# Four more embedding features looked up on TensorE instead of gathered, in a one-core recommendation tower

## The chip, the core and the metric

The kernel runs on one core of one Trainium2 chip. A core has a matrix engine (TensorE, "PE" in the profile, with its weight loads as "PEld"), a vector engine (VectorE, "DVE"), a scalar engine (ScalarE, "ACT"), a general engine that also issues gathers (GpSimd, "POOL"), and a queue engine that issues plain transfers (SyncE, "SP"). They run their own instruction streams and wait for each other by semaphores. The metric is the device time of one launch in microseconds.

## The reference

For each of 2048 samples, 26 features are looked up, each in its own table of rows of 128 numbers. Together with the sample's dense vector they make 27 vectors. All products of two of them go, with the dense vector, through three layers:

```
e = stack([tbl_f[ids[:, f]] for f in range(26)], axis=1)      # 2048 x 26 x 128
sd = einsum('bfd,bd->bf', e, dense)                           # 26 products with the dense vector
ss = einsum('bfd,bgd->bfg', e, e); pairs = ss[:, iu, ju]      # 325 products of two features
z = concatenate([dense, sd, pairs], axis=1)
h = concatenate([z, dense], axis=1)                           # 607 columns
h = maximum(h @ W_top1 + b_top1, 0)                           # 512
h = maximum(h @ W_top2 + b_top2, 0)                           # 256
y = h @ W_top3                                                # 1
```

Everything is fp32. One table has 125000 rows, nine have 12500, four have 1250, and twelve have 1000.

## The kernel before, in words

The samples go in 8 chunks of 256 (m), each in two halves of 128 (q). A feature reaches TensorE in one of two ways. **Gathered** features: POOL starts, per half and feature, one indirect DMA (line 262) that brings 128 rows into `rows[q]`; TensorE turns each with an identity matrix (`transposes`, line 638) into a bank of `psT`, four vectors to a bank, and ScalarE copies the bank into `vec` (line 405). The dense vector comes by a plain DMA and is turned with them. **Looked-up** features, seven with 1000 rows (`SMALL`): their tables lie in SBUF, split at the start into a high and a low part that the fast fp32r format holds exactly (`table_hi` by a ScalarE copy, `table_lo` by a VectorE subtraction, line 520). For a look-up VectorE compares the ids (`wanted`, copied to all partitions by SP) with row numbers, and so writes one-hot columns (line 542), 8 instructions of 256 elements for a feature; TensorE multiplies table pieces with them (`look_up`, line 619), 16 matmuls for a feature. The one-hots have two buffers of four pieces.

The 27 vectors of a sample stand side by side in `vec`. TensorE multiplies each sample's vectors with themselves (line 652, 32 samples to a batch), VectorE and ScalarE copy alternate batches into `gram`, SP stores `gram` to DRAM in four DMAs (line 348) and loads the products back in six (line 369) as `pairs`, where a row is a product and a column a sample. The first layer (lines 678 and 684) reads `pairs` and the dense vector, which it finds in `vec` with a stride. The second layer (line 703) runs in fp32r as three products of high and low halves, for which VectorE makes a low half of the hidden values (line 565). The third is line 709.

The work of chunk m on TensorE (`step`) is mixed by hand: in the first half the look-ups for chunk m+1, transposes for the second half of chunk m, and products of chunk m; in the second half look-ups and transposes for chunk m+1, the layers of chunk m-1, and products. A step has four places in each half. Steps 2 to 5 run in a loop of two steps, the last step (`last_step`) is written out by itself. `psT` has two banks, filled in one numbered order (`t_fill`, `small_fill`); a fill waits until the fill two earlier was copied away. POOL refills `rows[q]` group by group once the transposes have read it.

In the start, seven tables come through staging space in `gram`, and the look-ups of chunk 0 run feature by feature as the tables come in.

Of the kernel before, what the change touches and what calls it, by code (L numbers as in the profile page):

```python
# [4 lines left out]
FEATURES = 26  # L5
SMALL_ROWS = 1000
SMALL = 7
# [27 lines left out]
def dlrm_tower(nc: bass.Bass, dense, ids, small_ids, tables, w_pairs, w_top1, b_top1, w_top2, b_top2, w_top3, out):  # L35
# [6 lines left out]

# [4 lines left out]
    B, D = dense.shape  # L58
# [9 lines left out]
    Q = CHUNK // P  # L68
    S = 4

    E = 1
    STRIPS = S // E
    STRIP = P // STRIPS
    USED = (STRIPS - 1) * STRIP + E * V
    GROUPS = CHUNK // S
    SUBGROUPS = P // S
    BATCH = 8
# [3 lines left out]
    HALF = KS // 2  # L83
# [7 lines left out]
    NT = len(TGROUPS)  # L91
    NPAIRS = (SMALL + 1) // 2
    FIRST_SMALLS = SMALL - SMALL // 2

    QUARTERS = [[0], [1], [2], list(range(3, NT))]

    T_PLACE, PAIR_PLACE, HALF_FILLS = [], [], 0
    for h, ts in enumerate(QUARTERS):
        if h % 2 == 1:
            PAIR_PLACE.append(HALF_FILLS)  # L100
            HALF_FILLS += 1
        for t in ts:
            T_PLACE.append(HALF_FILLS)
            HALF_FILLS += 1
    MLP_FILLS = 4

    START_T = [[t for t in (2 * pair, 2 * pair + 1) if t < NT] for pair in range(NPAIRS)]
    START_PAIR = [pair + sum(len(ts) for ts in START_T[:pair]) for pair in range(NPAIRS)]

    def t_fill(m, q, t):  # L110

        if isinstance(m, int) and m == 0 and q == 0:
            return START_PAIR[t // 2] + 1 + t % 2
        alone = isinstance(m, int) and m == NCHUNK - 1 and q == 1
        return NPAIRS + NT + HALF_FILLS * (Q * m + q - 1) + (t if alone else T_PLACE[t])

    def looked_up(q, h):

        i = BATCHES * q + h
        return i if SMALL == Q * BATCHES or i < SMALL - 1 else {Q * BATCHES - 1: SMALL - 1}.get(i)  # L120

    def small_fill(m, pair):

        if isinstance(m, int) and m == 0:
            return START_PAIR[pair]
        return NPAIRS + NT + HALF_FILLS * (Q * (m - 1) + pair // 2) + PAIR_PLACE[pair % 2]

    def standing(m, u):

        return m if isinstance(m, int) else 2 + u  # L130

    def late(m, q):


        return isinstance(m, int) and m == NCHUNK - 2 and q == 1

    def following(m, u, q):

        if q + 1 < Q:
            return m, u, q + 1  # L140
        return None if isinstance(m, int) and m == NCHUNK - 1 else (m + 1, 1 - u, 0)

# [4 lines left out]
    with ctx:  # L147
# [6 lines left out]
        def sem(name):  # L154
            return ctx.enter_context(nc.semaphore(name))

        SLOTS = 2 * Q
        index = sb("index", [P, SLOTS, FEATURES], i32)
        rows = [sb(f"rows{n}", [P, (G + 1) * D]) for n in range(Q)]
        vec = [sb(f"vec{u}", [D, CHUNK * V]) for u in range(2)]  # L160
        gram = [sb(f"gram{u}", [P, 2, W, GROUPS]) for u in range(2)]
# [5 lines left out]
        wanted = sb("wanted", [P, SMALL, CHUNK], i32)  # L167
        row_of = sb("row_of", [P, KS])
        onehot = sb("onehot", [KP, 2, HALF, CHUNK], fp32r)
# [3 lines left out]
        w2_hi = sb("w2_hi", [P, J1, H2], fp32r)  # L173
        w2_lo = sb("w2_lo", [P, J1, H2], fp32r)
        b2 = sb("b2", [P, J2])
        w3 = sb("w3", [P, J2])
        hid1_hi = sb("hid1_hi", [P, J1, CHUNK], fp32r)
        hid1_lo = sb("hid1_lo", [P, J1, CHUNK], fp32r)
        hid2 = sb("hid2", [P, J2, CHUNK])
        y = hid2[0:1, 0, :]  # L180

        STAGES = 4
        RAW = KS * D
        staged = [gram[n // 2][:, :, :, :].rearrange("p e v n -> p (e v n)")[:, n % 2 * RAW:(n % 2 + 1) * RAW]
                  for n in range(STAGES)]
        w2_raw = staged[(SMALL + 1) % STAGES].rearrange("p (t n) -> p t n", t=J1)
        w1a, w1b = staged[SMALL % STAGES][:, 0:H1], staged[SMALL % STAGES][:, H1:2 * H1]

        psT = [pb(f"psT{i}", [P, 512]) for i in range(2)]
        psG = [pb(f"psG{i}", [P, 2, 512]) for i in range(2)]  # L190
# [3 lines left out]
        constants_ready = sem("constants_ready")  # L194
        w_loaded = sem("w_loaded")
        wd_ready = sem("wd_ready")
        w2_hi_ready = sem("w2_hi_ready")
        w2_ready = sem("w2_ready")
# [5 lines left out]
        wanted_ready = [sem(f"wanted_ready{i}") for i in range(2)]  # L204
# [4 lines left out]
        index_ready = [sem(f"index_ready{n}") for n in range(SLOTS)]  # L209
# [4 lines left out]
        products_clear = sem("products_clear")  # L214
        gram_full = [sem(f"gram_full{i}") for i in range(2)]
        gram_copied = [sem(f"gram_copied{i}") for i in range(2)]
# [4 lines left out]
        hid1_split = sem("hid1_split")  # L221
        y_stored = sem("y_stored")

        G_IN = BATCHES // 2
# [3 lines left out]
        def layer1(m, h):  # L228


            return psG[h][:, 0, :].rearrange("p (k n) -> p k n", k=2) if isinstance(m, int) and m == NCHUNK - 1 else psM[h]
# [3 lines left out]
        def over_chunks(eng, step, last_step=None):  # L235

            for u in range(2):
                step(u, u, u == 0, False)
            with eng.Fori(1, NCHUNK // 2 - 1) as c:
                for u in range(2):  # L240
                    step(2 * c + u, u, False, False)
            step(NCHUNK - 2, 0, False, False)
            if last_step:
                last_step(NCHUNK - 1, 1)
            else:
                step(NCHUNK - 1, 1, False, True)

        @block.gpsimd
        def _(pool):
# [17 lines left out]
            def step(m, u, first, last):  # L267
                for q in range(Q):
                    gather(m, u, q)
# [8 lines left out]
            over_chunks(pool, step)  # L278

        @block.sync  # L280
        def _(sp):
# [8 lines left out]
            def load_wanted(m, i):  # L290
# [519 lines left out]
```

## Time and profile before

| | |
|---|---|
| time, median of 3 runs | 423.02 us (421.53 to 423.67) |
| profiled execution | 423.88 us, its span 422.1 us |
| POOL busy | 292.1 us, 69% of the span |
| TensorE busy | 334.8 us, 79% |
| VectorE busy | 178.6 us, 42% |
| ScalarE busy | 165.6 us, 39% |
| mean granted clock of TensorE | 0.923 |

The span runs from the first to the last instruction. TensorE's matmuls overlap, so its busy time does not say how much of its peak is used; how long a group of matmuls takes is read from the starts of one group and the next. POOL's gathers are recorded with the time of their issue, not of their transfer.

### The profile page before, as it was taken

How to read it: one execution, taken by the hardware profiler on the slowest of the kernel's cores; microseconds unless marked ns; L12 is line 12 of the kernel's file. 1: busy time of each engine (PE TensorE's matmuls, PEld its weight loads, DVE VectorE, ACT ScalarE, POOL GpSimd, SP SyncE). 2: the span in 40 equal slices, each digit the busy share in tenths (PEclk: the TensorE clock that was granted, in tenths of full speed). 3: DMA queues.
4: the chain of work that ended last, by engine and by line, in shares of the span. 5: the costliest groups of instructions: out<-in, count | busy, mean ns of one | idle time of the engine just before them, and what ended most of it. 6: DMA issues, size and time to landing. Idle time of an engine off the chain costs nothing.

```text
span 422.1 us, 13650 instructions
## 1 busy us (share of the span) xinstructions
PE 334.8 (79%) x5824; PEld 284.4 (67%) x5824; DVE 178.6 (42%) x508; ACT 165.6 (39%) x226; POOL 292.1 (69%) x312
## 2 busy tenths in 40 slices
PE   0477588873999858997599688998899859868797
PEld 0366587762787746886488586888688747646685
DVE  1669665563235631366215273356335712310101
ACT  1265244641345431445133344454445423443112
POOL 6777777777777777777777777777777777774000
PEclk9989798998899968999789899999999969997699
DMA  5996544357223443254423635245724431343200
GB/s 89 244 232 176 150 103 112 91 139 131 61 57 100 123 109 92 55 120 130 113 58 64 141 107 107 57 97 129 138 55 102 126 90 55 81 133 74 54 17 0
DMA packets 53611, 43.39 MB, mean 103 GB/s; under 512 B 34312, under 2 KB 47207, under 8 KB 53554
## 3 DMA queue, kind: packets, MB, share of 16 engines
q1 hardware_dynamic: 43810, 22.59, 25.9%
q0 software_dynamic: 9728, 19.94, 16.7%
q8 instruction: 47, 0.77, 0.8%
q14 instruction: 10, 0.08, 0.1%
q10 hardware_dynamic: 16, 0.01, 0.0%
HBM read 36.76 MB, written 5.76 MB: 101 GB/s over the span
## 4 chain that ended last, share of the span: by engine, by line
POOL 57%; issue 21%; PE 12%; DMA 6%; ACT 1%; DVE 1%; POOLq 1%
POOL rows L262 57%; DMA rows<-in_tbl,index 5%; PE psM L684 3%; PE psT L619 2%; PE psM L703 1%; PE psM L678 1%; PE psG L684 1%; PE psG L652 1%; PE psT L638 1%; PE psG L678 1%; ACT vec L405 1%; DVE onehot L542 1%; PE psM L709 0%; DMA index<-in_ids 0%; POOLq L256 0%
## 5 line engine op out<-in xcount | busy, mean ns | idle before, releaser
L262 POOL DMA_INDIRECT rows<-in_tbl,index x304 | 291.1, 957 | 93.4 <-issue 90.9
L405 ACT ACTIVATE vec<-psT 128x256 f32<-128x256 f32 (+2 forms) x144 | 123.0, 974 | 151.0 <-PE psT L638 87.4
L542 DVE TENSOR_SCALAR onehot<-wanted,row_of 125x256 fp32r<-125x256 int32 x448 | 140.5, 383 | 93.9 <-PE psT L619 85.1
L619 PE MATMUL psT<-onehot,table_hi 125*128 125x256 f32 x448 | 125.5, 313 | 40.4 <-DVE table_lo L520 16.0
L619 PEld LDWEIGHTS psT<-onehot,table_hi 125*128 125x128 f32 x448 | 93.0, 208 | 45.2 <-issue 30.9
L619 PE MATMUL psT<-onehot,table_lo 125*128 125x256 f32 x448 | 119.0, 299 | 0.0
L619 PEld LDWEIGHTS psT<-onehot,table_lo 125*128 125x128 f32 x448 | 93.5, 209 | 0.5 <-issue 0.5
L638 PE MATMUL psT<-ident,rows 128*128 128x128 f32 x320 | 53.7, 295 | 39.1 <-DMA rows<-in_tbl,index 28.9
L638 PEld LDWEIGHTS psT<-ident,rows 128*128 128x128 f32 x320 | 38.6, 149 | 45.2 <-DMA rows<-in_tbl,index 19.8
L652 PEld LDWEIGHTS psG<-vec 128*27 128x27 f32 x4096 | 46.4, 109 | 18.3 <-issue 12.5
L652 PE MATMUL psG<-vec 128*27 128x26 f32 x4096 | 55.4, 196 | 2.9 <-ACT vec L405 1.9
L565 DVE SCALAR_TENSOR_TENSOR hid_lo<-psM,hid_hi 128x512 fp32r<-128x512 f32 x14 | 9.7, 692 | 95.5 <-ACT hid_hi L431 56.0
L684 PEld LDWEIGHTS psM<-pairs,w1p 118*128 118x128 f32 (+1 forms) x168 | 36.2, 216 | 17.4 <-issue 12.6
L684 PE MATMUL psM<-pairs,w1p 118*128 118x256 f32 (+1 forms) x168 | 46.4, 416 | 0.0
L678 PE MATMUL psM<-vec,w1d 128*128 128x256 f32 x56 | 30.9, 642 | 1.5 <-issue 1.5
L514 DVE COPY gram<-psG 123x208 f32<-123x208 f32 x32 | 16.9, 528 | 28.3 <-PE psG L652 25.3
L431 ACT ACTIVATE hid_hi<-psM 128x512 fp32r<-128x512 f32 x14 | 8.4, 598 | 50.4 <-PE psM L684 50.4
L405 ACT ACTIVATE gram<-psG 123x208 f32<-123x208 f32 x32 | 17.9, 559 | 7.7 <-PE psG L652 7.1
L405 ACT ACTIVATE table_hi<-gram 125x1024 fp32r<-125x1024 f32 x7 | 7.5, 1068 | 20.4 <-DMA gram<-in_tbl 20.4
L703 PE MATMUL psM<-hid_hi,w_hi 128*128 128x256 f32 x64 | 13.5, 292 | 0.0
L678 PEld LDWEIGHTS psM<-vec,w1d 128*128 128x128 f32 x56 | 11.1, 218 | 2.6 <-issue 1.3
L703 PE MATMUL psM<-hid_lo,w_hi 128*128 128x256 f32 x64 | 12.8, 281 | 0.0
(30 smaller groups left out, 105.4 us busy)
## 6 DMA issues: line engine op xcount, KB each, us to landing
products<-gram SPq DMA_DIRECT2D x28, 175.5 KB
rows<-in_tbl,index POOLq DMA_INDIRECT x304
wanted<-in_small_ids SPq DMA_DIRECT2D x8, 512.0 KB, 8.9
gram<-in_tbl SPq DMA_DIRECT2D x7, 448.0 KB
wanted<-in_small_ids SPq DMA_DIRECT2D x8, 384.0 KB
pairs<-products SPq DMA_DIRECT2D x21, 104.0 KB
rows<-in_r_dense_features SPq DMA_DIRECT2D x16, 64.0 KB
gram<-in_W_top SPq DMA_DIRECT2D x4, 256.0 KB
```

The lines of the kernel that those rows point to most:

```text
L262: pool.indirect_dma_start(out=rows[q][:, v * D:(v + 1) * D], out_offset=None, in_=tables[GATHERED[v]], in_offset=bass.IndirectOffsetOnAxis ...
L405: return act.activation(o, i, ACT.Copy)
L431: act.activation(hid1_hi[:, 2 * h:2 * h + 2, :], layer1(m, h)[:, :, :], ACT.Relu).then_inc(mlp_copied, 1)
L514: return dve.tensor_copy(o, i)
L542: last = dve.tensor_scalar(onehot[:, half, k, :], wanted[0:KP, i, :], row_of[0:KP, o:o + 1], None, ALU.is_equal)
L565: dve.scalar_tensor_tensor(hid1_lo[:, 2 * h:2 * h + 2, :], layer1(m, h)[:, :, :], 0.0, hid1_hi[:, 2 * h:2 * h + 2, :].bitcast(fp32), ALU.m ...
L619: last = pe.matmul(psT[bank][:, i % 2 * CHUNK:(i % 2 + 1) * CHUNK], part[:, i, o * D:(o + 1) * D], onehot[:, half, k, :], start=o == 0 and ...
L638: last = pe.transpose(psT[bank][:, v % 4 * P:(v % 4 + 1) * P], rows[q][:, v * D:(v + 1) * D], ident[:, :])
L652: last = pe.matmul(psG[h % 2][strip * STRIP:strip * STRIP + E * V, h // 2 % 2, g * E * W:(g + 1) * E * W], mine, mine.rearrange("d (s v) - ...
L678: pe.matmul(to, w1d[:, j * P:(j + 1) * P], vec[u][:, :].rearrange("d (n s v) -> d s n v", s=S, v=V)[:, :, groups, G], start=True, stop=False)
L684: last = pe.matmul(to, w1p[0:end, t, j * P:(j + 1) * P], mine[0:end, t, samples], start=False, stop=t == KT - 1)
L703: last = pe.matmul(psM[0][:, j, :], w[:, i, j * P:(j + 1) * P], x[:, i, :], start=i == 0 and w is w2_hi and x is hid1_hi, stop=i == J1 - 1 ...
```

## The change

`SMALL` goes from 7 to 11: eleven features are looked up and 15 gathered, so a half has 15 gathers in place of 19 and four groups of transposes in place of five. With that, these parts are rewritten:

- Look-ups go by pairs of features. A pair is done in four quarters (`CS`), each with two row pieces (`KC`) of both features: VectorE makes a quarter with two instructions of 2 x 256 elements, TensorE uses it in 8 matmuls. The eleventh feature stands alone. The one-hots have two buffers of one quarter each, the ids three slots of one pair each, refilled by SP in turn (`replace_wanted`).
- `psT` has four banks; a fill waits for the fill four earlier. ScalarE copies a pair's bank in one instruction for both halves, and copies the dense vector a second time into `dense_t`, packed, which the first layer reads.
- Products go in batches of 64 samples into one bank each, and `gram` holds one plane per chunk; ScalarE copies all of them.
- The second layer is plain fp32: one weight, one input, 8 matmuls for 24. Its weights are loaded as they are.
- In the start the tables come through six staging places in the second `vec`, and the chunk 0 look-ups go by pairs.
- SP stores chunk m-1's products at the start of step m and loads them back in the middle of its first half. The last step is shorter: products and transposes, then the layers of both chunks.

```diff
-SMALL = 7
+SMALL = 11
...
-    BATCH = 8
+    BATCH = 16
...
-    HALF = KS // 2
+
+    KC = 2
+    CS = KS // KC
...
+    PAIR_OF = [{0: 0, 1: 1, 2: 2, 3: 3}, {0: 4, 2: 5}]
...
+    BANKS = 4
...
-        onehot = sb("onehot", [KP, 2, HALF, CHUNK], fp32r)
+        onehot = sb("onehot", [KP, 2, KC, 2, CHUNK], fp32r)
...
+            def replace_wanted(m, pair):
+
+
+                sp.wait_ge(onehot_ready, CS * (NPAIRS * m + pair + 1))
...
+                load_wanted(m + (pair + WANTED_SLOTS) // NPAIRS, (pair + WANTED_SLOTS) % NPAIRS)
```

VectorE's one-hots and its order in the start, after the change:

```python
def onehots(m, pair, parts):
    slot, n = pair % WANTED_SLOTS, min(2, SMALL - 2 * pair)
    used = (CS - 1) * (NPAIRS * m + pair)
    for c in parts:
        ...
        if c >= 2:
            dve.wait_ge(onehot_used, used + c - 1)
        ...
        for k in range(KC):
            o = c * KC + k
            last = dve.tensor_scalar(onehot[:, c % 2, k, 0:n, :], wanted[0:KP, slot, 0:n, :],
                                     row_of[0:KP, o:o + 1], None, ALU.is_equal)
        last.then_inc(onehot_ready, 1)
...
for pair in range(NPAIRS):
    onehots(0, pair, range(0, 2))
    for i in range(2 * pair, min(2 * pair + 2, SMALL)):
        split(i)
    onehots(0, pair, range(2, CS))
```

SP's and TensorE's steps after the change:

```python
# SP, step m
store_products(m - 1, 1 - u, None)
refill(m, u, 0)
replace_wanted(m + 1, 0)
if not first:
    load_pairs(m - 1, None)
for pair in (1, 2):
    replace_wanted(m + 1, pair)
if not near_end:
    replace_wanted(m + 1, 3)
refill(m, u, 1)
...
# TensorE, step m
for q in range(Q):
    for h in range(SLOTS):
        if h in PAIR_OF[q]:
            look_up(m + 1, 1 - u, PAIR_OF[q][h])
        transposes(*following(m, u, q), h)
        if q == 1 and not first:
            mlp(m - 1, 1 - u, h)
        if h % 2 == 1:
            products_of(m, u, q, h // 2)
```

How the order of the instructions moves is shown at two places. The first is VectorE at the end of the start, from the last looked-up features of chunk 0 to the one-hots for step 0. `onehot` are one-hots, `table_lo` the subtractions of tables, `w1d` the sum of the two dense weights. Before:

```order
L542 TENSOR_SCALAR onehot<-wanted,row_of 125x256 x8
L520 TENSOR_TENSOR table_lo<-gram,table_hi 125x1024
L542 TENSOR_SCALAR onehot<-wanted,row_of 125x256 x8
L557 TENSOR_TENSOR w1d<-gram 128x512
L560 TENSOR_TENSOR w_lo<-gram,w_hi 128x1024
```

After:

```order
L497 TENSOR_TENSOR table_lo<-vec,table_hi 125x1024 x2
L520 TENSOR_SCALAR onehot<-wanted,row_of 125x512 x4
L520 TENSOR_SCALAR onehot<-wanted,row_of 125x256 x4
L497 TENSOR_TENSOR table_lo<-vec,table_hi 125x1024
L520 TENSOR_SCALAR onehot<-wanted,row_of 125x256 x4
L535 TENSOR_TENSOR w1d<-vec 128x512
```

The subtractions, one after each feature's one-hots before, now stand two by two between the halves of a pair's one-hots, and the one for the second layer's weights is gone.

The second place is SP in step 1. `products` are the stores to DRAM, `pairs` the loads, `wanted` the ids, `rows` the dense vectors. Before, step 1 has:

```order
L288 DMA rows<-in_r_dense_features 128x128
L284 DMA index<-in_ids 128x26
L294 DMA wanted<-in_small_ids 128x4x256
L288 DMA rows<-in_r_dense_features 128x128
L284 DMA index<-in_ids 128x26
L294 DMA wanted<-in_small_ids 128x3x256
L348 DMA products<-gram 702x1x64 x4
L369 DMA pairs<-products 104x1x256
```

After:

```order
L302 DMA products<-gram 702x1x64 x4
L262 DMA rows<-in_r_dense_features 128x128
L258 DMA index<-in_ids 128x26
L269 DMA wanted<-in_small_ids 128x2x256
L324 DMA pairs<-products 104x1x256
L324 DMA pairs<-products 13x256
```

The stores and loads, which closed the step and belonged to its own chunk, now open it and belong to the chunk before; five more loads of `wanted` follow the loads of `pairs` in the step.

## Rows read from the trace of the kernel before

**Rows 1.** The page, part 4: shares of the chain that ended last, by engine.

```profile
POOL 57%; issue 21%; PE 12%; DMA 6%; ACT 1%; DVE 1%; POOLq 1%
```

**Rows 2.** Timeline of POOL: first and last gather (start, us, what, idle before).

```profile
2.64 1.10 POOL L262 DMA_INDIRECT rows<-in_tbl,index  x1 [1.03 <-DMA index<-in_ids]
...
385.17 0.95 POOL L262 DMA_INDIRECT rows<-in_tbl,index  x1 [0.30 <-issue]
```

**Rows 3.** Timeline of TensorE: transposes that waited for gathered rows.

```profile
209.17 1.11 PE L638 MATMUL psT<-ident,rows 128*128 128x128 f32 x4 [4.65 <-DMA rows<-in_tbl,index]
```

**Rows 4.** Timeline of TensorE: second layer in two following steps.

```profile
272.27 0.48 PE L703 MATMUL psM<-hid_hi,w_hi 128*128 128x256 f32 x2
...
314.09 0.48 PE L703 MATMUL psM<-hid_hi,w_hi 128*128 128x256 f32 x2
```

**Rows 5.** Timeline of TensorE: pieces of one step at the full clock.

```profile
216.82 0.38 PE L619 MATMUL psT<-onehot,table_hi 125*128 125x256 f32 x1
...
218.80 0.60 PE L638 MATMUL psT<-ident,rows 128*128 128x128 f32 x4
219.24 1.09 PE L678 MATMUL psM<-vec,w1d 128*128 128x256 f32 x2
220.15 1.48 PE L684 MATMUL psM<-pairs,w1p 118*128 118x256 f32 x6
221.46 1.10 PE L678 MATMUL psM<-vec,w1d 128*128 128x256 f32 x2
...
223.79 0.74 PE L652 MATMUL psG<-vec 128*27 128x26 f32 x64
224.45 0.66 PE L638 MATMUL psT<-ident,rows 128*128 128x128 f32 x4
224.87 0.48 PE L703 MATMUL psM<-hid_hi,w_hi 128*128 128x256 f32 x2
...
227.87 0.98 PE L652 MATMUL psG<-vec 128*27 128x26 f32 x64
228.84 0.38 PE L619 MATMUL psT<-onehot,table_hi 125*128 125x256 f32 x1
```

**Rows 6.** Instructions of lines 542 and 520: shortest, median, longest in ns.

```profile
L542 DVE TENSOR_SCALAR onehot<-wanted,row_of x448: 316/343/595, 11.5 to 365.7; 125x256 fp32r<-125x256 int32 x150
...
L520 DVE TENSOR_TENSOR table_lo<-gram,table_hi x7: 1218/1226/1271, 14.7 to 40.0; 125x1024 fp32r<-125x1024 f32 x7
```

**Rows 7.** Timeline of ScalarE: the second of the second layer's two copies.

```profile
228.43 0.47 ACT L437 ACTIVATE hid<-psM,b 128x256 f32<-128x256 f32 x1
```

**Rows 8.** Timeline of ScalarE: copies of tables 1 and 3 in the start.

```profile
16.83 1.06 ACT L405 ACTIVATE table_hi<-gram 125x1024 fp32r<-125x1024 f32 x1 [2.24 <-DMA gram<-in_tbl]
...
25.11 1.06 ACT L405 ACTIVATE table_hi<-gram 125x1024 fp32r<-125x1024 f32 x1 [1.63 <-DMA gram<-in_tbl]
```

**Rows 9.** Timeline of TensorE: first look-up of step 0.

```profile
49.28 0.55 PE L619 MATMUL psT<-onehot,table_hi 125*128 125x256 f32 x1 [4.16 <-DVE onehot L542]
```

**Rows 10.** Timeline of TensorE: first matmul behind the loop's back edge.

```profile
237.96 0.38 PE L619 MATMUL psT<-onehot,table_hi 125*128 125x256 f32 x1 [4.04 <-issue]
```

**Rows 11.** Timeline of SP: stores and loads of chunk 6 and a half of chunk 7.

```profile
365.17 4.28 SPq L348 DMA_DIRECT2D products<-gram  x4
373.53 3.75 SPq L369 DMA_DIRECT2D pairs<-products  x6
383.54 3.56 SPq L348 DMA_DIRECT2D products<-gram  x4
389.74 3.73 SPq L369 DMA_DIRECT2D rows<-products  x6
```

**Rows 12.** The page, part 6: index columns (count, size, median us to landing).

```profile
index<-in_ids SPq DMA_DIRECT2D x16, 13.0 KB, 2.8
```

**Rows 13.** Timeline of TensorE: the last layer of the last chunk.

```profile
418.88 1.02 PE L709 MATMUL psM<-hid,w 128*1 128x256 f32 x4 [0.93 <-ACT hid L437]
```

**Rows 14.** Instructions of the tile wanted: us from issue to landing.

```profile
DMA to landing us min/median/max: 8.2/8.9/10.2
```

More of the change, by code:

```diff
@@ L265, in gather, with step @@
                             ).then_inc(rows_ready[q][t], 16)
-            def step(m, u, first, last):
+            def step(m, u):
                 for q in range(Q):
@@ L461, in step @@
-            def step(m, u, first, last):
-                for q in range(Q):
-                    for h in range(BATCHES):
-                        if h % 2 == 1:
-                            if late(m, q):
-                                batch(m, u, q, h)
-                            copy_pair(m + 1, 1 - u, q * NPAIRS // 2 + h // 2).then_inc(t_copied, 1)
-                        for t in QUARTERS[h]:
-                            copy_transposes(*following(m, u, q), t).then_inc(t_copied, 1)
-                        if q == 1 and not first and not (late(m, q) and h >= 2):
-                            mlp(m - 1, h)
-                        if h % 2 == 1 and not late(m, q):
-                            batch(m, u, q, h)
@@ new lines, in step @@
+            def step(m, u):
+                first = isinstance(m, int) and m == 0
+                for q in range(Q):
+                    for h in range(SLOTS):
+                        if h in PAIR_OF[q]:
+                            copy_pair(m + 1, 1 - u, PAIR_OF[q][h])
+                        copy_transposes(*following(m, u, q), h)
+                        if q == 1 and not first:
+                            mlp(m - 1, h)
+                        if h % 2 == 1:
+                            batch(m, u, q, h // 2)
@@ L569, in batch, with step @@
[L569 to L587 removed]
+            def step(m, u):
+                for pair in range(NPAIRS):
+                    onehots(m + 1, pair, range(CS))
@@ L677, in mlp @@
                         to = layer1(m, h)[:, j % 2, samples]
-                        pe.matmul(to, w1d[:, j * P:(j + 1) * P],
-                                  vec[u][:, :].rearrange("d (n s v) -> d s n v", s=S, v=V)[:, :, groups, G],
-                                  start=True, stop=False)
+                        pe.matmul(to, w1d[:, j * P:(j + 1) * P], dense_t[u][:, :, groups], start=True, stop=False)
                         for t in range(KT):
@@ L731, in step @@
                             mlp(m - 1, 1 - u, h)
[L732 to L733 removed]
+                        if h % 2 == 1:
+                            products_of(m, u, q, h // 2)
             def last_step(m, u):
[L738 to L745 removed]
@@ L759, in _ @@
             for pair in range(NPAIRS):
-                for i in range(2 * pair, min(2 * pair + 2, SMALL)):
-                    look_up(0, 0, i)
-                for t in START_T[pair]:
-                    transposes(0, 0, 0, t)
+                if pair < NT:
+                    transposes(0, 0, 0, pair)
+                look_up(0, 0, pair)
             over_chunks(pe, step, last_step)
```

499 lines of the change are left out of this document (202 added, 297 removed).

## The prediction

> **What bounds the kernel now.** I read the chain of waits first: 57% of it is POOL and 21% is "issue" [rows 1], so the path runs through the queue that starts the gathers. POOL's timeline says the same: the first of 304 gathers starts at 2.64 us and the last at 385.17 [rows 2], one every (385.17 - 2.64) / 303 = 1.26 us, and in between it practically never stands still. TensorE waits for it: 4.65 us in front of transposes whose rows had not landed [rows 3]. A chunk has 2 x 19 gathers, 48.0 us of POOL. TensorE needs less: where no gather is late, the second layers of two chunks start at 272.27 and 314.09 [rows 4], 41.8 us apart. So 38 gathers set the pace, and about 36 us of tail follow the last one.
>
> **What a step of TensorE is made of.** At the full clock (granted 1.0 there, 2.4 GHz) the starts in [rows 5] give: one feature's look-up, 16 matmuls, 218.80 - 216.82 = 1.98 us, 0.124 each; four transposes 0.44; one first-layer matmul over the dense vector, read out of `vec` with a stride, 0.91; three over the pairs 221.46 - 220.15 = 1.31, or 0.437 each; 24 split matmuls of the second layer 3.00; 32 products 0.66 in one place and 0.97 in the other, 0.8 taken. Before, a step is 7 x 1.98 + 10 x 0.44 + 8 x 0.8 + 4 x (0.91 + 1.31) + 3.0 + 0.9 for the last layer = 37.4, and 41.8 with some 4 us of waits for ScalarE's copies. The parts thus add up to what is seen.
>
> **The change part by part.** *Gathers.* Four features fewer take 4 x 16 = 64 of the 304 instructions, 64 x 1.26 = 81 us of POOL; a chunk needs 30 x 1.26 = 37.9. From there TensorE is late next.
>
> *Look-ups.* Four more features are 64 matmuls a step, 64 x 0.124 = 7.9 us, eight transposes go (2 x 0.44). A pair is now done in four parts of 8 matmuls (0.99 us), and VectorE makes a part with two instructions of 512 elements into one of two buffers. The trace has only 256 elements: 316 ns at least, 343 median, 595 at most; a two-input operation on 1024 takes 1226 [rows 6]. Bounds: 0.38 us if width cost nothing (about what a slow one of 256 takes); 0.58 if each of 256 more elements costs 1.04 ns, as 1024 / 1226 nearly has it. But at that price 256 elements alone would be 267 of the 316 ns and leave 49 for the start, while the two-input row leaves 1226 - 1065 = 161. With 161 of fixed cost, 256 elements cost some 155, so 512 cost about 0.32 + 0.13 to 0.16: I take 0.45, 0.9 for a part. The Trainium skill's "VectorE: DVE Perf Modes", section "Mode 2×_2P", states that a one-source operation from SBUF to SBUF handles two elements per cycle even in fp32; by it the same 0.45 comes out, by one element per cycle the 451 of the second rival.
>
> A pair then runs so (us from its first matmul, two parts ready): part 0 to 0.99, its buffer free 0.2 later at 1.19 when its last matmul has drained; VectorE fills it until 2.09; TensorE, done with part 1 at 1.98, starts part 2 at 2.19 and ends at 3.18; part 3 is ready at 3.08 and ends at 4.17. That is 4.2 for a pair, 0.2 of it a wait; the next pair's part 1 is ready at 5.27, in time. The single eleventh feature takes 2.7 by the same chain with 4 matmuls a part.
>
> *First layer.* The dense vector gets a packed copy (`dense_t`), so its four matmuls cost 0.437 and not 0.91: 16 x 0.437 = 7.0 against 8.9. The copy is 16 more ScalarE instructions of 128x128, hidden there.
>
> *Second layer.* 8 plain fp32 matmuls at 0.437 = 3.5 against 3.0. VectorE's subtraction goes, off the path. The last layer now follows one group of transposes behind: the two ReLU copies end at 228.43 + 0.47 = 228.90 [rows 7], 1.4 after the layer's last matmul is issued, 0.44 of it covered: 0.9 of waiting.
>
> *Step:* 5 x 4.2 + 2.7 + 8 x 0.44 + 6.4 + 7.0 + 3.5 + 0.9 + 0.9 = 45.9, with a little for register work 46. Step 0 has no layers: 33.7. Low end 43.5 (no wait for one-hots, products at 0.66); high end 49 (0.58, and a wait for ids). At 46 POOL, with 37.9, never is the bound. ScalarE's copies lie beside TensorE's matmuls, since psT now has four banks instead of two and a copy may end three fills late; a gather may be 8 us late and cost nothing.
>
> *Start.* This is what was free before, because POOL ran beside it, and is on the path now. Two tables must be in before the first pair. Before, table 1 was there at 16.83 and table 3 at 25.11 [rows 8]; 1.4 MB between them in 8.3 us, and the first ids are 256 KB less, so table 1 at about 15.4. Copy and subtraction (1.06 + 1.23) give the first look-up at 17.8. From there each pair is one chain: TensorE uses parts 0 and 1, VectorE makes 2 and 3, TensorE uses them, VectorE makes the next 0 and 1 (ready at 5.27) and only then subtracts two tables (2 x 1.2): 7.7 us per pair at the full clock. At the low of its two clocks (1.2 GHz, to which it had fallen in the wait of [rows 3]) four transposes last 1.11 against 0.60 to 0.66 [rows 3, 5]; a part is then some 1.7 and the chain, with the drain longer too, 10.5. The Trainium skill's "TensorE: Matmul & The Clock Gate", Part 1, calls the throttled state the default, to which idling leads back; here the engine idles 3 us in each chain, and before it the whole time until the first table is in. I take 10.5 for the first, 9.1 for the next four, less 1.7 for the last with one table, and 3.7 for that feature's look-up, the sum of the two dense weights and the first one-hots of step 0: 17.8 + 10.5 + 4 x 9.1 - 1.7 + 3.7 = 66.7. Bounds 61 (full clock) and 73 (low). Before, step 0 began at 49.28 [rows 9].
>
> *Loop and tail.* TensorE stood 4.04 us at the loop's back edge [rows 10]; with the clock behind it 5. The tail is SP's: from the end of step 6 the stores of chunk 6 start after 1.4; loads start 373.53 - 365.17 = 8.4 behind stores and take 3.75; for a half chunk 389.74 - 383.54 = 6.2 and 3.73, twice [rows 11]; a landing like that of the index columns, 2.8 [rows 12]: 1.4 + 8.4 + 3.75 + 2 x (6.2 + 3.73) + 2.8 = 36.2. Then the last half's first layer 3.7, second layer with its ReLU 3.6, ReLU 1.4, and 422.1 - 418.88 = 3.2 for the last layer and the store [rows 13]: 48. It is 44 if landings are faster, 52 if they are slower.
>
> *Sum:* 66.7 + 33.7 + 6 x 46 + 5 + 48 = 429.4 of span, and 1.8 around it as in the profiled run (423.88 - 422.1): **431 us**, 1.7% above the profiled 423.88, which itself is 0.2% over the median 423.02. 0.5% (2.1 us) is about what a measurement can tell from no change.
>
> **The rivals.** *TensorE never waits for one-hots (faster).* Were the wide one-hots 0.38, a pair is 3.96, the start's chains are 0.4 shorter, and dense work holds the full clock in the start: 60.5 + 32 + 6 x 44.3 + 4 + 48 + 1.8 = 412. For it: 512 elements in one instruction pay the fixed cost once. Against: 3 us of idle per chain. It decides below 421, where ten of the 19 us have come.
>
> *One element per cycle (slower still).* At 0.58 a pair is 4.7: 2.5 per step, 17 in all, and 4 in the start: 451. For it: the two-input row; against: the 316.
>
> *Late ids.* SP issues the stores, then the ids of pair 3, then the loads of pairs, which wait for the stores, and only then the ids of pair 4: at 1.4 + 8.4 + 3.75 = 13.6 of the step or a little later. Pair 3 starts at 3 x 4.6 + 1.6 = 15.4, pair 4 is wanted at 21.6 and a part takes VectorE 0.9, so the ids are needed by 20.7. A transfer of 512 KB lands in 8.2 to 10.2 us, median 8.9 [rows 14]; at that the one-hots of pair 4 are some 2 late, 13 over the run: 444, and 453 at the longest landing. Against: half the bytes, by which I put it at 5 to 6, in time.
>
> *The change buys what it takes from POOL.* With 240 gathers still the pace, 2.6 + 240 x 1.26 + 37 = 342. Against: TensorE's 46 > 37.9, worked out from its own rows.
>
> **How the numbers follow.** Forecast (422 to 440) 0.45; faster rival 0.24; one element per cycle 0.15; late ids 0.12; POOL's pace 0.04. The forecast's own range is 421 to 441. To leave out no more than 2 in 10 the range takes in most of the faster rival and the two slow ones: 412 to 453. Faster by over 0.5% (below 420.9) are the faster rival, POOL's pace less what falls near no change, 0.25; within 0.5% 0.13, from the edges of the forecast and the faster rival; slower 0.62.
>
> **What would show it.** Right: POOL stands idle between groups of gathers, waiting for transposes; TensorE has no wait on gathered rows in steady steps; steps of 45 to 47 us; the first look-up of step 0 at 62 to 72; the one-hots near 0.45 each; 0.2 us gaps inside pair look-ups put down to VectorE; second layer 3.5. Wrong: gathers still in the chain; one-hots at 0.58 or below 0.4; VectorE waiting for ids in pair 4; a start under 60.

## The result, and the profile after

The changed kernel takes 444.3 us (442.2 to 448.2), the kernel before 422.4 beside it: 1.053 times as long, interval 1.045 to 1.061. The forecast was 431: slower, as forecast, but by 5.3% and not by some 2%, and beyond the 441 at which the forecast's own range ended. Times are medians of all executions and ratios leave out those in a slower state, above all one of 552.6 us at a granted clock of 0.656 in the kernel with doubled columns below. The profiled execution took 442.21 with a span of 440.4; the sum had put the span at 429.4. So 11.0 us of span have to be found.

First, from the page of the kernel after, the engines' busy time, the instruction queue (packets, MB, share) and the chain that ended last:

```profile
PE 372.4 (85%) x6208; PEld 332.8 (76%) x6208; DVE 180.9 (41%) x399; ACT 185.4 (42%) x213; POOL 247.0 (56%) x248
...
q8 instruction: 51, 0.84, 0.8%
...
PE 76%; issue 9%; DVE 8%; ACT 3%; DMA 2%; POOL 1%; DVEq 0%
```

Against [rows 1], POOL went from 57% to 1% and TensorE from 12% to 76%. That is the change of bound which was forecast. What was not is a part of the "issue 9%": stretches in which TensorE stood still between products and the profile shows nothing that it waited for. ("Issue" was 21% before, on a chain that ran mostly through POOL.)

Where the 11 us are, the first look-up of each chunk tells (TensorE's timeline: the openings of steps 0 to 6, each with the look-ups of the chunk that follows):

```profile
62.99 0.36 PE L566 MATMUL psT<-onehot,table_hi 125*128 125x256 f32 x1 [0.38 <-DVE onehot L520]
100.68 0.38 PE L566 MATMUL psT<-onehot,table_hi 125*128 125x256 f32 x1
147.28 0.39 PE L566 MATMUL psT<-onehot,table_hi 125*128 125x256 f32 x1
195.92 0.38 PE L566 MATMUL psT<-onehot,table_hi 125*128 125x256 f32 x1
248.34 0.57 PE L566 MATMUL psT<-onehot,table_hi 125*128 125x256 f32 x1 [3.46 <-issue]
298.70 0.38 PE L566 MATMUL psT<-onehot,table_hi 125*128 125x256 f32 x1
347.97 0.35 PE L566 MATMUL psT<-onehot,table_hi 125*128 125x256 f32 x1
```

| stretch | forecast | after | difference |
|---|---|---|---|
| start, to 62.99 | 66.7 | 63.0 | -3.7 |
| step 0 | 33.7 | 37.7 | +4.0 |
| steps 1 to 5 with the back edge | 5 x 46 + 5 = 235 | 247.3 | +12.3 |
| step 6 and the tail, to 440.4 | 46 + 48 = 94 | 92.4 | -1.6 |

Steps 1 to 5 hold the miss: 46.6, 48.6, 52.4, 50.4 and 49.3. The critical chain inside step 3 shows what lengthens them (start, us, what):

```profile
205.34 0.87 PE psG L601 x57
206.21 1.13 issue
207.34 0.66 PE psG L601 x46
208.00 2.08 PE psT L566 x16
...
217.46 0.95 PE psG L601 x68
...
218.94 1.47 issue
...
220.65 1.19 PE psT L566 x8
```

Two batches of products (L601) took 208.00 - 205.34 = 2.66 and 220.65 - 217.46 = 3.19 us, where 2 x 0.8 stood in the sum: in each TensorE stops in the middle, waiting for no semaphore. Grouped over the run (busy us, mean ns, then idle before and its enders):

```profile
L601 PE MATMUL psG<-vec 128*27 128x26 f32 x4096 | 53.8, 194 | 20.1 <-issue 15.5 <-ACT vec L396 2.1
```

Before, the same 4096 matmuls had 2.9 us of idle in front of them, none of it put down to "issue":

```profile
L652 PE MATMUL psG<-vec 128*27 128x26 f32 x4096 | 55.4, 196 | 2.9 <-ACT vec L405 1.9
```

They went in batches of 32 samples (64 matmuls, [rows 5]), now in 64 (128 matmuls with 128 weight loads). The trace also holds the instruction queue's transfers: 51 blocks of 16,384 bytes. TensorE has 2 x 6208 matmuls and loads; if these blocks are its own, that is some 240 a block, about one batch. Two such blocks began to arrive at 204.56 and 217.69; TensorE went on at 207.34 and 220.40, 2.8 and 2.7 later. From this came two theories: **instruction supply** (a batch uses up a block faster than the next one comes), and **contention** (the gaps lie where stores, loads and ids are moving, which slow everything).

### The profile page after: what moved, and what is told of

It reads as the page before. It is cut to its first block, busy times and chain, and to the rows that moved or that the text cites. A ratio compares the mean times of both kernels' runs of the same rounds, so it can differ in the third digit from the quotient of the medians.

```text
span 440.4 us, 14371 instructions
## 1 busy us (share of the span) xinstructions
PE 372.4 (85%) x6208; PEld 332.8 (76%) x6208; DVE 180.9 (41%) x399; ACT 185.4 (42%) x213; POOL 247.0 (56%) x248
## 4 chain that ended last, share of the span: by engine, by line
PE 76%; issue 9%; DVE 8%; ACT 3%; DMA 2%; POOL 1%; DVEq 0%
PE psT L566 38%; PE psG L601 11%; PE psM L629 8%; DVE onehot L520 7%; PE psM L636 6%; PE psT L583 5%; PE psM L625 3%; DMA rows<-in_tbl,index 2%; DVE table_lo L497 2%; PE psM L641 2%; ACT vec L396 1%; PE psG L629 1%; ACT hid L429 1%; POOL rows L236 1%; ACT hid L428 0%
## 5 line engine op out<-in xcount | busy, mean ns | idle before, releaser
L236 POOL DMA_INDIRECT rows<-in_tbl,index x240 | 246.0, 1025 | 125.9 <-issue 68.1
L520 DVE TENSOR_SCALAR onehot<-wanted,row_of 125x512 fp32r<-125x512 int32 (+1 forms) x384 | 166.4, 482 | 201.3 <-PE psT L566 189.8
L566 PE MATMUL psT<-onehot,table_hi 125*128 125x256 f32 x704 | 191.6, 307 | 24.2 <-DVE table_lo L497 11.2
L396 ACT ACTIVATE vec<-psT 128x512 f32<-128x512 f32 x112 | 124.0, 1192 | 138.8 <-PE psT L566 138.7
L566 PE MATMUL psT<-onehot,table_lo 125*128 125x256 f32 x704 | 180.9, 291 | 1.6 <-issue 1.6
L566 PEld LDWEIGHTS psT<-onehot,table_hi 125*128 125x128 f32 x704 | 140.8, 200 | 38.6 <-issue 16.7
L566 PEld LDWEIGHTS psT<-onehot,table_lo 125*128 125x128 f32 x704 | 141.3, 201 | 0.0
L601 PE MATMUL psG<-vec 128*27 128x26 f32 x4096 | 53.8, 194 | 20.1 <-issue 15.5
L601 PEld LDWEIGHTS psG<-vec 128*27 128x27 f32 x4096 | 45.5, 106 | 31.2 <-issue 26.2
L396 ACT ACTIVATE gram<-psG 123x416 f32<-123x416 f32 x32 | 29.5, 921 | 34.6 <-PE psG L601 34.5
L636 PE MATMUL psM<-hid,w 128*128 128x256 f32 x128 | 29.1, 381 | 0.0
L636 PEld LDWEIGHTS psM<-hid,w 128*128 128x128 f32 x128 | 23.6, 190 | 3.3 <-ACT hid L426 0.4
```

Source lines behind the costliest of these rows:

```text
L236: pool.indirect_dma_start(out=rows[q][:, v * D:(v + 1) * D], out_offset=None, in_=tables[GATHERED[v]], in_offset=bass.IndirectOffsetOnAxis ...
L396: return act.activation(o, i, ACT.Copy)
L520: last = dve.tensor_scalar(onehot[:, c % 2, k, 0:n, :], wanted[0:KP, slot, 0:n, :], row_of[0:KP, o:o + 1], None, ALU.is_equal)
L566: last = pe.matmul(psT[bank][:, f * CHUNK:(f + 1) * CHUNK], part[:, 2 * pair + f, o * D:(o + 1) * D], onehot[:, c % 2, k, f, :], start=f = ...
L601: last = pe.matmul(psG[g][STRIP * s:STRIP * s + V, n * W:(n + 1) * W], vec[u][:, at:at + V], vec[u][:, at:at + W], start=True, stop=True)
L636: last = pe.matmul(psM[0][:, j, :], w2[:, t, j * P:(j + 1) * P], hid1[:, t, :], start=t == 0, stop=t == J1 - 1)
```

## The experiments

### The products spread, and bunched

The first kernel issues each batch in two halves, one per slot, as before the change; buffers, copies and signals stay those of 64 samples.

```
-                        if h % 2 == 1:
-                            products_of(m, u, q, h // 2)
+                        products_of(m, u, q, h // 2, h % 2)
...
-                for n in range(BATCH):
+                for n in {None: range(BATCH), 0: range(BATCH // 2), 1: range(BATCH // 2, BATCH)}[half]:
...
-                last.then_inc(gram_full, 1)
+                if half != 0:
+                    last.then_inc(gram_full, 1)
```

> The products are issued as in the kernel before: 32 samples after each of the four groups of transposes of a half, and not 64 after every second one. The same matmuls, the same columns. Theory 1 (instruction supply: TensorE works through a batch of 64 samples, 256 instruction records in some 1.45 us, faster than its next block of instructions comes, and stands 1 to 2.4 us): the gaps in the products fall under 0.5 us or vanish, the products of a step cost 6.4 to 7 instead of 8 to 10 us, a step 46 to 47, the whole 424 to 432. Theory 2 (the first half of a step has transfers of ids, loads and stores that slow everything down, instructions among it): the gaps stay where they are in time, and the whole is 440 to 446.

Measured: 432.8 us, 1.023 of before (1.018 to 1.027), 11.5 below the changed kernel and 0.8 above the first theory's range. The group of its products, and from TensorE's timeline the openings of steps 1 to 4:

```profile
L603 PE MATMUL psG<-vec 128*27 128x26 f32 x4096 | 54.3, 192 | 10.3 <-issue 8.2 <-ACT vec L396 1.9
```

```profile
98.12 0.39 PE L566 MATMUL psT<-onehot,table_hi 125*128 125x256 f32 x1
144.42 0.38 PE L566 MATMUL psT<-onehot,table_hi 125*128 125x256 f32 x1
190.88 0.38 PE L566 MATMUL psT<-onehot,table_hi 125*128 125x256 f32 x1
243.33 0.58 PE L566 MATMUL psT<-onehot,table_hi 125*128 125x256 f32 x1 [5.03 <-issue]
```

Steps of 46.3 and 46.5, as the sum had them, 52.45 with the back edge, and 47.2 and 47.0 behind it. Of the 8.2 us of "issue" left, 6.25 stand in the tail, where the batches still run back to back; in steps 0 to 5 it fell from 9.4 to 2.0. Since the hand-over of a batch to ScalarE did not change, this speaks for the issue of instructions and against the buffers. The edit also lets products run while the two ReLU copies of the second layer are made, but that is worth little: the transposes of steps 1 to 5 with this wait take 4.1 instead of 4.2 to 4.3 a step, the products 7.3 instead of 8.7 on average.

The second does the opposite: both batches of a half in one run of 512 instructions (ScalarE's copies moved with them).

```
-                        if h % 2 == 1:
-                            products_of(m, u, q, h // 2)
+                        if h == SLOTS - 1:
+                            for g in range(BATCHES):
+                                products_of(m, u, q, g)
```

> Both batches of a half (128 samples, 512 records, some 2.9 us without a stop) are issued back to back behind the half's last group of transposes; ScalarE's copies of them move with them. Theory 1 (instruction supply): each such run meets at least one and mostly two ends of a block, gaps of 1.5 to 3 us at each of the 14 runs, the whole 450 to 460. Theory 2 (transfers in the first half of a step): gaps only in the first half's run, fewer places to meet one, 438 to 446.

Measured: 481.4 us, 1.135 of before (1.128 to 1.142), past even the first theory's range. The group, and TensorE's timeline where the products of the second half of chunk 6 and of the first half of chunk 7 follow each other, 512 matmuls in one run:

```profile
L602 PE MATMUL psG<-vec 128*27 128x26 f32 x4096 | 57.9, 201 | 46.2 <-issue 41.3 <-ACT vec L396 1.9
```

```profile
431.55 1.28 PE L602 MATMUL psG<-vec 128*27 128x26 f32 x128 [1.49 <-issue]
435.00 1.71 PE L602 MATMUL psG<-vec 128*27 128x26 f32 x128 [2.17 <-issue]
438.55 1.76 PE L602 MATMUL psG<-vec 128*27 128x26 f32 x128 [1.84 <-issue]
442.56 0.48 PE L602 MATMUL psG<-vec 128*27 128x26 f32 x19 [2.24 <-issue]
```

The instruction queue's transfers there (start + duration in us, bytes, from the trace's records of queue 8):

```
429.18+0.93 16384   432.66+0.93 16384   436.23+0.96 16384   439.76+1.39 16384
```

Here stops and blocks stand side by side. TensorE runs exactly 128 matmuls with their 128 loads, stands 1.5 to 2.2 us, runs the next 128, and the stops follow the blocks: each run begins 2.3 to 2.8 us after a block began to arrive. A run of 1.3 to 1.8 us uses up a block, and the blocks come only every 3.5 us. Of the 37.1 us more than in the changed kernel, 25.8 are stops in the products; what the rest is was not worked out, but the mean granted clock of the profiled execution is lower too, 0.900 against 0.953.

### The transfers of ids thinned

```
-                part = small_ids[2 * pair:2 * pair + n, bass.ds(m * CHUNK, CHUNK)]
+                size = CHUNK if isinstance(m, int) and m == 0 else 16
+                part = small_ids[2 * pair:2 * pair + n, bass.ds(m * CHUNK, size)]
```

> The loads of ids for all chunks after the first carry 16 of 256 columns, so later chunks look up stale ids, and the largest transfer of a step goes from 256 KB to 16 KB. Theory 1 (instruction supply): the gaps in the products stay, 1 to 2.4 us each, and the time falls by at most the late ids of step 0 (1 to 3 us): 440 to 444. Theory 2 (contention with the transfers of ids): the gaps go, 424 to 432.

Measured: 438.2 us (436.4 to 441.7), 1.033 of before; the profiled execution is the slowest, 441.7.

```profile
L602 PE MATMUL psG<-vec 128*27 128x26 f32 x4096 | 55.6, 194 | 16.4 <-issue 11.9 <-ACT vec L397 1.9
```

The gaps stay at their places: in steps 2 to 5 they come where 26, 55, 6, 26, 55 and 6 matmuls of a batch are left, in both kernels, whose TensorE programs are the same. Two of them, in TensorE's timeline here (in the changed kernel they stand at 207.34 and 220.40, 1.13 and 1.47 long):

```profile
206.81 0.87 PE L602 MATMUL psG<-vec 128*27 128x26 f32 x55 [0.87 <-issue]
219.56 0.25 PE L602 MATMUL psG<-vec 128*27 128x26 f32 x6 [0.76 <-issue]
```

So a place in the program decides where TensorE stops, and not what is moving at that time. But the gaps get shorter: in steps 0 to 5 5.6 us are left of 9.4, 0.4 to 1.1 each where 1 to 2.4 were expected. Some 6 us were won, 2 more than instruction supply allowed; VectorE waits for ids no more after the start (in the changed kernel it does five times, 0.5 to 1.2 us), and a lighter load may bring blocks sooner. Contention as the main cause falls; that it lengthens the gaps isn't excluded.

### The loop written out

```
-            with eng.Fori(1, NCHUNK // 2 - 1) as c:
-                for u in range(2):
-                    step(2 * c + u, u)
...
+            for m in range(NCHUNK - 1):
+                step(m, m % 2)
```

> The loop over steps is written out, so that there is no back edge; the work and its order stay. If the back edge costs what the trace shows there (3.47 us of standing still, and about 2.1 in the pair behind it at the low clock): 5 to 6 less, 436 to 439. Rival: a written-out program only moves the fetching, each engine then meets new blocks of instructions all along, and the gaps in the products are as many: no change or slower, 441 to 448.

Measured: 433.9 us (429.2 to 438.9), 1.029 of before (1.021 to 1.037): 10.4 less, where 5 to 6 were expected from the back edge alone. The profiled execution is the fastest, 429.2. The openings of steps 3 and 4 in TensorE's timeline, and the products' group:

```profile
193.68 0.39 PE L562 MATMUL psT<-onehot,table_hi 125*128 125x256 f32 x1
240.58 0.39 PE L562 MATMUL psT<-onehot,table_hi 125*128 125x256 f32 x1
```

```profile
L597 PE MATMUL psG<-vec 128*27 128x26 f32 x4096 | 55.0, 193 | 12.9 <-issue 8.2 <-ACT vec L392 1.9
```

Step 3 takes 46.9 and not 52.4. Of these 5.5 us, 3.46 stood at the back edge; the rest is about the two stops in the products of that step, 1.13 and 1.47, which are gone here. Step 4, behind the edge, takes 47.5 and not 50.4. The products' "issue" falls from 15.5 to 8.2, against the rival, and 6.9 of what is left stand in the tail: in steps 0 to 5 only 1.3 us are left of 9.4, in the same batches of 64. So the size of a batch does not by itself make a stop. Why straight code meets fewer isn't settled; one profile of the fastest execution can also show too few.

### The start: subtraction moved, and finer buffers

In the first, VectorE subtracts the next pair's tables before parts 2 and 3 of the present pair.

```
                 onehots(0, pair, range(0, 2))
-                for i in range(2 * pair, min(2 * pair + 2, SMALL)):
+                if pair == 0:
+                    for i in range(2):
+                        split(i)
+                    onehots(0, pair, range(2, CS))
+                for i in range(2 * pair + 2, min(2 * pair + 4, SMALL)):
                     split(i)
-                onehots(0, pair, range(2, CS))
+                if pair > 0:
+                    onehots(0, pair, range(2, CS))
```

> Only the start is changed: VectorE subtracts the two tables of the next pair ahead of parts 2 and 3 of the present pair's one-hots, while TensorE still works on parts 0 and 1, and not behind them. Theory (in the start each pair is one chain TensorE, VectorE, TensorE, VectorE, of which the subtractions are 2.4 us): the waits of 2.8 to 3.5 us on the subtraction go or shrink to about 1, a pair takes some 6.5 in place of 8.5, the first look-up of step 0 starts at about 55 in place of 63, the whole is 434 to 438. Rival (the tables' own arrival paces the start, or parts 2 and 3 become as late as the subtraction was): the waits move from the subtraction to the one-hots and the whole stays at 441 to 446.

Measured: 440.7 us (437.8 to 443.8), 1.042 of before (1.035 to 1.050); step 0 begins at 60.07, 2.9 sooner and not 8. VectorE's and TensorE's timelines:

```profile
27.48 1.23 DVE L497 TENSOR_TENSOR table_lo<-vec,table_hi 125x1024 fp32r<-125x1024 f32 x1 [1.43 <-ACT table_hi L396]
28.62 1.67 DVE L520 TENSOR_SCALAR onehot<-wanted,row_of 125x512 fp32r<-125x512 int32 x4
```

```profile
29.55 0.38 PE L571 MATMUL psT<-onehot,table_hi 125*128 125x256 f32 x1 [3.66 <-DVE onehot L520]
```

The time lies between theory and rival, and its range overlaps that of the changed kernel. In the trace the rival holds: the subtraction waits 1.43 us for ScalarE's copy of the table, with the one-hots now queued behind it, and TensorE's wait of some 3 us mostly changes its name.

In the second, the same one-hot storage is cut into four buffers of one row piece.

```
-    KC = 2
+    KC = 1
-        onehot = sb("onehot", [KP, 2, KC, 2, CHUNK], fp32r)
+        onehot = sb("onehot", [KP, 4, KC, 2, CHUNK], fp32r)
-                    if c >= 2:
-                        dve.wait_ge(onehot_used, used + c - 1)
+                    if c >= 4:
+                        dve.wait_ge(onehot_used, used + c - 3)
```

> The one-hots go through four buffers of one row piece in place of two buffers of two, the same storage and the same instructions of 512 elements, so a buffer is free after 4 matmuls and VectorE may run two parts ahead. Theory (the 0.2 us waits inside the pairs come from two buffers that are handed over whole, 0.2 to 0.25 a pair and more in the single feature): a pair takes 4.0 in place of 4.2, a step 1.0 to 1.5 less, the start some 2 less, the whole 434 to 439. Rival (the waits are the cost of VectorE's own pace, 0.46 per instruction against 0.5 per 4 matmuls, or the eight more signals per pair cost as much): 441 to 446.

Measured: 425.9 us (423.4 to 431.3), 1.011 of before (1.004 to 1.019): 18.5 less where 5 to 10 were expected. Step 0 begins at 53.57, 9.4 sooner; steps 1 to 5 take 241.5, 5.8 less. The start's VectorE shows why it won most there:

```profile
32.04 3.82 DVE L520 TENSOR_SCALAR onehot<-wanted,row_of 125x512 fp32r<-125x512 int32 x8 [0.85 <-PE psT L566]
35.79 2.35 DVE L497 TENSOR_TENSOR table_lo<-vec,table_hi 125x1024 fp32r<-125x1024 f32 x2
38.98 3.82 DVE L520 TENSOR_SCALAR onehot<-wanted,row_of 125x512 fp32r<-125x512 int32 x8 [0.85 <-PE psT L566]
```

The last four one-hots of one pair and the first four of the next now run without a stop, and the subtractions of that next pair follow: 38.98 - 32.04 = 6.9 us per pair, against 8.6 in the changed kernel (below), where VectorE stopped two or three times per pair for a buffer and here stops once. I had expected 2 us there, having counted the pieces and not the stops.

### The edits together

> Three edits together: products of 32 samples per slot, the start's subtractions ahead, the four finer one-hot buffers. If they add up (11.5 measured for the first, 8 and 7 expected of the others): 415 to 420. If they stand in one another's place (each fills time in which the next wait ends anyway): 425 to 430.

> The three edits together and the loop over steps written out. The back edge is 5.9 of the loop's steps where the products are spread (52.45 against some 46.5): so 5 to 6 below the kernel with the three edits alone, 410 to 414, under the kernel before. Rival: written out, more instructions are fetched for the first time by each engine and the gain is under 2.

Measured: 412.6 us, 0.977 of before (0.972 to 0.982), and written out 405.6, 0.956 (0.949 to 0.964): both below what was expected, which had put the finer buffers at 8 and not at 18.5, and 7.0 apart. Added up, the three edits would have given 444.3 - 11.5 - 3.6 - 18.5 = 410.7; but step 0 began at 57.70, later than with the finer buffers alone. So the edit of the start was left out:

> Spread products and the four finer one-hot buffers, without the edit of the start. The start of the kernel with all three edits began step 0 at 57.70, that of the finer buffers alone at 53.57: if the moved subtraction is a loss beside the finer buffers, the start comes back to about 53.6 and the whole is 407 to 410. Rival (the two starts differ for another reason, and the steps of the three edits need it): 411 to 414, as with all three.

> The same without the loop: 5 to 7 less, as between the two kernels with all three edits (412.6 and 405.6): 400 to 404. Rival: the gain of writing the loop out was noise of instruction blocks and does not repeat: 406 to 410.

Measured: 410.5 us (407.8 to 413.4), 0.970 of before (0.964 to 0.976), step 0 beginning at 54.85; and written out 405.3 (400.4 to 406.8), 0.953 (0.945 to 0.960). Both lie between their two expectations. The first is not told apart from the kernel with all three edits (412.0 to 414.9), nor the second from its pair (402.3 to 408.4). Nor is the later start shown to come from the moved subtraction: written out, step 0 begins at 57.35 without it. Either written-out version beats both kernels. Spread products with finer buffers make steps of 44.1 to 44.7 in the written-out loop, some 2 less than the spread products alone (TensorE's timeline, openings of steps 2 and 3 of the version written out):

```profile
134.44 0.39 PE L562 MATMUL psT<-onehot,table_hi 125*128 125x256 f32 x1
178.56 0.38 PE L562 MATMUL psT<-onehot,table_hi 125*128 125x256 f32 x1
```

### Longer instructions, as many

```
-                        last = pe.matmul(psG[g][STRIP * s:STRIP * s + V, n * W:(n + 1) * W],
-                                         vec[u][:, at:at + V], vec[u][:, at:at + W], start=True, stop=True)
+                        last = pe.matmul(psG[g][STRIP * s:STRIP * s + V, n * W:(n + 2) * W],
+                                         vec[u][:, at:at + V], vec[u][:, at:at + W].unsqueeze(1).broadcast_to([D, 2, W]),
+                                         start=True, stop=True, skip_group_check=True)
```

> Every product matmul streams its 26 columns twice (the second copy falls where the next sample's products are written, so the result is the same), in batches of 64 as in the changed kernel: the same number of instructions, each about twice as long (some 22 in place of 11 ns, 1.3 us more for a batch of 64, 32 batches: some 42 us if nothing hides it). Theory 1 (instruction supply): the slower pace leaves the next block time to come, the gaps in the products shrink under 0.5 us, and the cost is less than its own time by what the gaps were: 472 to 478. Rival (batches of 64 cost what they cost for another reason, a hand-over of their buffers or of the transposes): the gaps stay, 483 to 488.

> The same doubled columns in batches of 32 per slot. With short instructions the two cadences lie 11.5 us apart (444.3 and 432.8). Theory 1: with long instructions they lie 0 to 4 apart, 471 to 475 here. Rival: they stay 9 to 13 apart, 471 to 475 here and 483 to 488 there.

Measured: 450.9 us, 1.066 of before (1.062 to 1.070), and spread 436.7, 1.029 (1.024 to 1.035): 14.3 apart. Neither total is in a theory's range, and the distance, taken alone, speaks against instruction supply, which had 0 to 4, and lies beyond the rival's 9 to 13. But the premise of the test failed: the doubled columns cost far less than I had put: 32 samples take 0.99 where they took 0.74, 4 ns more per matmul and not 11. So the batch stayed far under the 3.5 us of a block, and the totals can't tell the theories apart. The group of the first:

```profile
L601 PE MATMUL psG<-vec 128*27 128x52 f32 x4096 | 67.2, 213 | 12.3 <-issue 9.7 <-ACT vec L396 2.4
```

Busy time grew by 13.4 us and "issue" fell from 15.5 to 9.7. The products of steps 1 to 5 go from 8.7 to 9.3 us a step here, and from 7.3 to 8.2 where they are spread: they grow less where there was more to wait for, which fits instruction supply but is a small difference of single profiles. The stops come again with 26, 55, 6, 26, 55 and 6 matmuls left. In the tail the period stayed (TensorE's timeline):

```profile
402.93 1.80 PE L601 MATMUL psG<-vec 128*27 128x52 f32 x128 [1.78 <-issue]
406.65 0.46 PE L601 MATMUL psG<-vec 128*27 128x52 f32 x19 [1.93 <-issue]
```

The starts lie 3.72 apart; with short instructions it was 3.45, 3.55 and 4.01 above.

## Why the prediction was right in its direction and wrong in its size

**The bound.** Right. POOL stands idle 125.9 us over 240 gathers, 56.6 of it waiting for transposes; TensorE waits for gathered rows once, at the very start.

```profile
L236 POOL DMA_INDIRECT rows<-in_tbl,index x240 | 246.0, 1025 | 125.9 <-issue 68.1 <-PE psT L583 56.6 <-DMA index<-in_ids 1.2
```

**The failed step: the products' 6.4 us in the step's sum, "8 x 0.8".** That took two rows of 32 samples, each with other work around it [rows 5], as the price per 32 of a batch of 64. From start to start in TensorE's timeline the products of steps 1 to 5 take 7.0, 8.5, 9.8, 8.4 and 9.8 us (the 3.46 at the back edge not counted), 43.4 in place of 32, and those of step 0 8.3. Of the 11.4 too many, 7.6 are stops, six of them: the change issues 64 samples in one run, and such a run can meet the end of an instruction block, so that the two batches shown cost 2.66 and 3.19 and not 1.6. The other 3.8 are pace: a batch without a stop takes 1.79 (232.73 to 234.52). That the diff doubled the batch stood in it to be read; the step priced the matmuls and not the stretch they come in. With the issue spread again the products of these steps take 36.5 and the kernel 432.8, 11.5 less. That this is so near the 431 is partly luck: there the start is 3.8 shorter than forecast and steps 0 to 5 are 5.9 longer. And with the loop written out the same batches take 38.4, so a run of 64 does not cost this by itself; what the loop adds stays open.

**The one-hots.** Right: 0.45 was taken, measured by form:

```profile
L520 DVE TENSOR_SCALAR onehot<-wanted,row_of 125x512 fp32r<-125x512 int32 x320 | 146.3, 505 | 132.5 <-PE psT L566 120.9 <-DMA wanted<-in_small_ids 9.7
```

146.3 / 320 = 0.457 from one to the next. The rival at 0.58 falls, and so does the one at 0.38. The trace agrees here with the Trainium skill's "VectorE: DVE Perf Modes", section "Mode 2×_2P", which has a one-source operation between tensors in SBUF handle two elements per cycle.

**The other pieces of a step.** Right: the look-ups of a pair take 4.17 in step 3 (195.92 to 200.09; 4.2 forecast) and those of the single feature 2.67 (234.52 to 237.19; 2.7); one first-layer matmul over the dense vector and three over the pairs take 1.73 (225.27 to 227.00: 0.43 each, 0.437 forecast), the second layer 3.45 (237.63 to 241.08; 3.5), and the wait for the two ReLU copies is 0.66 behind four transposes of 0.44 (0.9). TensorE's timeline in step 3:

```profile
225.27 0.60 PE L625 MATMUL psM<-dense_t,w1d 128*128 128x256 f32 x2
...
227.00 0.60 PE L625 MATMUL psM<-dense_t,w1d 128*128 128x256 f32 x2
...
237.63 3.62 PE L636 MATMUL psM<-hid,w 128*128 128x256 f32 x16
241.08 0.60 PE L583 MATMUL psT<-ident,rows 128*128 128x128 f32 x4
242.18 0.81 PE L641 MATMUL psM<-hid,w 128*1 128x256 f32 x3 [0.49 <-ACT hid L429]
```

**The start.** Mechanism right, 3.7 too long. The first look-up came at 15.93 (17.8 forecast), the first pair took 24.61 - 15.93 = 8.7 (10.5), and from there to step 0 it was 38.4, as forecast, though only in the sum. Each pair is a chain that ends in the subtraction:

```profile
24.61 0.39 PE L566 MATMUL psT<-onehot,table_hi 125*128 125x256 f32 x1 [2.81 <-DVE table_lo L497]
...
50.42 0.55 PE L566 MATMUL psT<-onehot,table_hi 125*128 125x256 f32 x1 [3.49 <-DVE table_lo L497]
```

The pairs between are (50.42 - 24.61) / 3 = 8.6 each, 9.1 forecast; what follows 50.42 took 12.6 where 9.1 - 1.7 + 3.7 = 11.1 stood. I had let the clock be low in the first; the five pairs as windows (us, busy and count of PE, PEld, DVE, ACT, POOL, then PEclk, DMA share, GB/s):

```profile
15.90:24.60 8.70, 5.90 (x38) 5.46 (x36) 5.88 (x10) 4.71 (x5) 6.87 (x7) 1.00 1.06 240
24.60:33.50 8.90, 6.00 (x37) 5.79 (x37) 6.01 (x10) 4.98 (x5) 7.38 (x6) 0.81 1.06 224
33.50:41.40 7.90, 4.71 (x37) 4.30 (x37) 6.03 (x10) 4.53 (x5) 6.38 (x6) 1.00 1.02 230
41.40:50.40 9.00, 5.53 (x32) 5.34 (x33) 6.00 (x10) 4.02 (x5) 7.17 (x7) 0.74 0.69 168
50.40:58.90 8.50, 6.46 (x33) 6.31 (x33) 4.54 (x9) 1.18 (x1) 6.67 (x7) 0.68 0.22 58
```

The first pair and the third ran at 1.00, the others at 0.81, 0.74 and 0.68, though TensorE stands some 3 us still at the end of each of the first four. The Trainium skill's "TensorE: Matmul & The Clock Gate", Part 1, has the throttled state as the one that idling leads back to; by these rows such idling did so in some stretches and not in others. The low clock was priced on the first pair, which ran at the full one, and by the 12.6 above too lightly on what follows 50.42.

**Late ids.** Partly true: five waits of VectorE for ids of 0.5 to 1.2 us in the steps after step 0, 3.9 in all, not 2 in each. They land in 5.4 us, as put. That this rival had named 444 is chance: without these waits the kernel takes 438.2, and with the ids as they are and the products spread 432.8.

**Back edge and tail.** TensorE stands 3.46 at the back edge, and the look-ups behind it, in step 4, take 26.6 where those of step 3 and step 5 take 23.9 and 24.2, 0.6 of it a stop; the granted clock from 248 to 252 us is 0.50, the lower level. Together that is some 5.5 (5 forecast). Step 6 with the tail is 92.4 (94 forecast).

## What to carry over

Price a run of very short matmuls by the stretch it stands in, not only by the piece: where about as many of them follow each other as a block of instructions holds, or more, look for "issue" inside the group, put the block transfers beside it, and interleave the run with longer work. And where two engines hand buffers back and forth, finer pieces of the same storage may be worth more than moving work across the waits: 18.5 us here against 3.6.

## What the runs showed of the hardware

TensorE's instructions come in blocks of 16,384 bytes, some 240 to 256 of them each here; run dry, it gets one every 3.5 us (block starts of the run with 512 matmuls). Over the whole kernel this is no limit, 51 blocks in 440 us; in a batch of 128 matmuls at some 11 ns it can be, with stops of 1 to 2.4 us, up to 3.5 in runs of 256. The stops keep their places in the program where kernels have the same order of TensorE's work; their length changes, and in straight code most of those in the steps were gone. A second copy of the 26 columns costs 4 ns per matmul where the first costs 11. At the loop's back edge TensorE stands 3.5 to 5.4 us in the kernels that keep the loop.
